# Output images stored whole, and the last pair finished and stored in four groups of chunks

### What does this kernel compute?

```python
xn  = group_norm(x, groups=32, eps=1e-5)              # no affine part
s   = sign(xn)                                        # value of the binary activation
bw  = mean(|w|, per output channel) * sign(w)         # value of the binary weight
y   = conv3x3(s, bw, stride=1, padding=1)             # 128 -> 128 channels
y   = (y - bn_mean) * gamma / sqrt(bn_var + 1e-5) + beta
out = x + (y + xn)
```

### What was edited?

All pairs but the last two store each image in one transfer, after its second group is finished, and the loads of two pairs follow these stores. The last pair but one is stored in two groups as before. The last pair has four groups, of 2, 2, 2 and 1 chunks, in ScalarE's eviction, TensorE's subtraction, VectorE's finish and the stores; its last two groups finish the second image first.

```diff
--- before.py
+++ after.py
@@ -43,6 +43,8 @@
     GR = [(0, 4), (4, 7)]
     G = len(GR)
 
+    GRL = [(0, 2), (2, 4), (4, 6), (6, 7)]
+
     PKR = [(0, 28), (28, 56)]
     PKN = len(PKR)
 
@@ -63,6 +65,12 @@
 
     def there(n):
         return 0 <= n < P
+
+    def groups(n):
+        return GRL if n == P - 1 else GR
+
+    def group_of(n, c):
+        return [lo <= c < hi for lo, hi in groups(n)].index(True)
 
     with ExitStack() as ctx:
         def sb(name, shape, dt=F32):
@@ -158,20 +166,29 @@
             def load(n, h):
                 b = n % NB
                 if n >= NB:
-                    sp.wait_ge(stored[b][h], 16 * G * (n // NB))
+                    sp.wait_ge(stored[b][h], 16 * (n // NB))
                 elif n == NB - 1 and h == 1:
 
                     sp.wait_ge(w_signed, 2)
                     sp.wait_ge(w_turned, 1)
                 sp.dma_start(xt[b][:, h, :], x_v[2 * n + h]).then_inc(x_loaded[b][h], 16)
 
-            def store_first(n, g):
-                lo, hi = GR[g][0] * CHUNK, GR[g][1] * CHUNK
+
+            def store_first(n):
+                sp.wait_ge(top_done, G * (n + 1))
+                sp.dma_start(out_v[2 * n], xt[n % NB][:, 0, :]).then_inc(stored[n % NB][0], 16)
+
+            def store_second(n):
+                sp.wait_ge(bot_done, G * (n + 1))
+                sp.dma_start(out_v[2 * n + 1], xt[n % NB][:, 1, :]).then_inc(stored[n % NB][1], 16)
+
+            def store_first_group(n, g):
+                lo, hi = groups(n)[g][0] * CHUNK, groups(n)[g][1] * CHUNK
                 sp.wait_ge(top_done, G * n + g + 1)
                 sp.dma_start(out_v[2 * n, :, lo:hi], xt[n % NB][:, 0, lo:hi]).then_inc(stored[n % NB][0], 16)
 
-            def store_second(n, g):
-                lo, hi = GR[g][0] * CHUNK, GR[g][1] * CHUNK
+            def store_second_group(n, g):
+                lo, hi = groups(n)[g][0] * CHUNK, groups(n)[g][1] * CHUNK
                 sp.wait_ge(bot_done, G * n + g + 1)
                 sp.dma_start(out_v[2 * n + 1, :, lo:hi], xt[n % NB][:, 1, lo:hi]).then_inc(stored[n % NB][1], 16)
 
@@ -180,21 +197,28 @@
                 load(n, 0)
                 load(n, 1)
 
-            for n in range(0, P + 2, 2):
+            for n in range(-1, P - 1, 2):
                 for m in (n, n + 1):
-                    if there(m - 1):
-                        store_first(m - 1, 1)
-                        store_second(m - 1, 1)
-                    if there(m):
-                        store_first(m, 0)
-                        store_second(m, 0)
-                for m in (n + NB - 1, n + NB):
+                    if 0 <= m < P - 2:
+                        store_first(m)
+                        store_second(m)
+                for m in (n + NB, n + NB + 1):
                     if NB <= m < P:
                         load(m, 0)
                         load(m, 1)
+            for g in range(G):
+                store_first_group(P - 2, g)
+                store_second_group(P - 2, g)
+            for g in range(2):
+                store_first_group(P - 1, g)
+                store_second_group(P - 1, g)
+            for g in range(2, len(GRL)):
+                store_second_group(P - 1, g)
+                store_first_group(P - 1, g)
             for b in range(NB):
                 for h in range(2):
-                    sp.wait_ge(stored[b][h], 16 * G * ((P - 1 - b) // NB + 1))
+                    last = (P - 1 - b) // NB * NB + b
+                    sp.wait_ge(stored[b][h], 16 * (last // NB + (len(groups(last)) if last >= P - 2 else 1)))
 
         @block.gpsimd
         def _(pool):
@@ -303,11 +327,12 @@
                                bias=group[n % 2][:, h, 0:1]).then_inc(signed, 1)
 
             def second(n, g):
-                lo, hi = GR[g]
+                lo, hi = groups(n)[g]
                 act.wait_ge(sums_done, G * n + g + 1)
                 if n >= 1:
-                    act.wait_ge(bot_done, G * (n - 1) + g + 1)
-                    act.wait_ge(top_ready, G * (n - 1) + g + 1)
+                    before = G * (n - 1) + group_of(n - 1, lo) + 1
+                    act.wait_ge(bot_done, before)
+                    act.wait_ge(top_ready, before)
                 act.activation(bot[:, lo * CHUNK:hi * CHUNK].rearrange("o (q m) -> o q m", q=hi - lo),
                                conv[:, lo:hi, 0:CHUNK], ACT.Copy, scale=TICK / (B * UNIT)).then_inc(bot_ready, 1)
 
@@ -322,7 +347,8 @@
                 if there(n + 3):
                     mean(n + 3)
                 if there(n):
-                    second(n, 1)
+                    for g in range(1, len(groups(n))):
+                        second(n, g)
                 if there(n + 2):
                     sign(n + 2, 0)
                     sign(n + 2, 1)
@@ -347,23 +373,23 @@
                     .then_inc(summed, 1)
 
             def sums(n, c):
-                g = [lo <= c < hi for lo, hi in GR].index(True)
+                g = group_of(n, c)
 
                 need = [hi >= min(H, ROWS * (c + 1) + 1) for lo, hi in PKR].index(True) + 1
                 pe.wait_ge(packed, PKN * n + need)
                 if n >= 1:
-                    pe.wait_ge(top_done, G * (n - 1) + g + 1)
+                    pe.wait_ge(top_done, G * (n - 1) + group_of(n - 1, c) + 1)
                 for t in range(TAPS):
                     ky, kx = taps[t]
                     last = pe.matmul(conv[:, c, 0:CHUNK], wT[:, t, :],
                                      pk[n % 2][:, c * ROWS + ky:(c + 1) * ROWS + ky, kx:kx + W],
                                      start=(t == 0), stop=(t == TAPS - 1))
-                if c + 1 == GR[g][1]:
+                if c + 1 == groups(n)[g][1]:
                     last.then_inc(sums_done, 1)
 
             def take_out(n, g):
                 pe.wait_ge(bot_ready, G * n + g + 1)
-                for c in range(*GR[g]):
+                for c in range(*groups(n)[g]):
                     last = pe.matmul(conv[:, c, 0:CHUNK], negb[:, :], bot[:, c * CHUNK:(c + 1) * CHUNK],
                                      start=False, stop=True, skip_group_check=True)
                 last.then_inc(top_ready, 1)
@@ -377,13 +403,18 @@
                     sum_group(n + 1)
                 if there(n):
                     sums(n, 1)
-                if there(n - 1):
+                if n == P:
+                    for g in range(2, len(GRL)):
+                        take_out(n - 1, g)
+                elif there(n - 1):
                     take_out(n - 1, 1)
                 if there(n):
                     sums(n, 2)
+                    if n == P - 1:
+                        take_out(n, 0)
                     sums(n, 3)
                     sums(n, 4)
-                    take_out(n, 0)
+                    take_out(n, 1 if n == P - 1 else 0)
                     sums(n, 5)
                     sums(n, 6)
 
@@ -479,7 +510,11 @@
                     channel_tuples(n + 2)
                 if n == 0:
                     normalization()
-                if there(n - 1):
+                if n == P:
+                    for g in range(2, len(GRL)):
+                        finish_second(n - 1, g)
+                        finish_first(n - 1, g)
+                elif there(n - 1):
                     finish_first(n - 1, 1)
                     finish_second(n - 1, 1)
                 if there(n + 1):
@@ -487,6 +522,9 @@
                 if there(n):
                     finish_first(n, 0)
                     finish_second(n, 0)
+                    if n == P - 1:
+                        finish_first(n, 1)
+                        finish_second(n, 1)
                 if there(n + 1):
                     pack(n + 1, 1)
```

### What does the profiler show before the change?

The page is one execution under the profiler, slowest core; times in us unless marked ns, Lnnn a source line. Parts: engine busy times, 40 slices in busy tenths (PEclk is TensorE's granted clock), DMA queues, the critical chain, the costliest instruction groups (busy, mean ns, idle before and its releaser), DMA issues.

```text
span 527.2 us, 6683 instructions
## 1 busy us (share of the span) xinstructions
PE 482.8 (92%) x2313; PEld 405.3 (77%) x2313; DVE 479.1 (91%) x533; ACT 460.9 (87%) x260; POOL 357.9 (68%) x338
## 2 busy tenths in 40 slices
PE   0089999999999999999999998999999999998993
PEld 0078888888888787878878787887878788787882
DVE  1678999999999999999999998999999998998765
ACT  5899999999998989899898998989899998988620
POOL 1158767777788666668866667876666787666790
PEclk9999999999999999999999999999999999999998
DMA  8999996999999999999999999999999999996556
GB/s 299 426 426 422 369 392 256 398 396 424 424 422 405 422 430 416 426 404 426 422 420 430 406 427 412 413 407 422 426 411 428 406 427 419 418 402 259 244 225 263
DMA packets 28400, 206.54 MB, mean 392 GB/s; under 512 B 3664, under 2 KB 3664, under 8 KB 20176
## 3 DMA queue, kind: packets, MB, share of 16 engines
q1 hardware_dynamic: 27792, 206.12, 95.1%
q10 hardware_dynamic: 576, 0.00, 0.1%
HBM read 103.35 MB, written 102.76 MB: 391 GB/s over the span
## 4 chain that ended last, share of the span: by engine, by line
DVE 38%; DMA 34%; PE 12%; issue 7%; SPq 3%; ACT 3%; POOL 2%; DVEq 1%; ACTq 0%
DMA xt<-in_x_dram 34%; DVE tuples L431 12%; DVE xt L469 11%; PE conv L358 11%; DVE pk L453 7%; DVE xt L461 6%; SPq L166 2%; PE conv L367 1%; ACT s L302 1%; POOL xt L249 1%; SPq L176 1%; DVEq L67 1%; ACT bot L311 1%; ACT junk L290 1%; ACT junk L295 1%
## 5 line engine op out<-in xcount | busy, mean ns | idle before, releaser
L358 PE MATMUL conv<-pk,wT 128*128 128x448 f32 x2016 | 456.5, 380 | 17.3 <-DVE pk L453 9.1
L358 PEld LDWEIGHTS conv<-pk,wT 128*128 128x128 f32 x2016 | 377.6, 189 | 67.7 <-issue 21.8
L249 POOL TENSOR_SCALAR xt<-xt,xscale,xbias 128x1568 f32<-128x1568 f32 x128 | 213.5, 1683 | 121.8 <-DVE pk L453 118.4
L302 ACT ACTIVATE s<-xt,group 128x3136 fp8e4<-128x3136 f32 x64 | 182.8, 2905 | 5.6 <-DVE group L446 5.1
L431 DVE BATCH_NORM_STATS2 tuples<-xt 128x6 f32<-128x448 f32 x224 | 120.2, 609 | 16.7 <-DMA xt<-in_x_dram 16.7
L461 DVE SCALAR_TENSOR_TENSOR xt<-conv,oscale,xt 128x1792 f32<-128x1792 f32 x64 | 116.4, 1819 | 10.3 <-PE conv L367 10.1
L469 DVE SCALAR_TENSOR_TENSOR xt<-bot,oscale,xt 128x1792 f32<-128x1792 f16 x64 | 120.8, 1887 | 0.0
L453 DVE SCALAR_TENSOR_TENSOR pk<-s 128x1568 fp32r<-128x1568 fp8e4 x64 | 114.2, 1786 | 2.1 <-ACT s L302 2.1
L311 ACT ACTIVATE bot<-conv 128x1792 f16<-128x1792 f32 x64 | 93.8, 1466 | 24.1 <-PE conv L358 24.0
L290 ACT ACTIVATE junk<-xt 128x3136 fp8e4<-128x3136 f32 x32 | 90.3, 2821 | 23.2 <-DMA xt<-in_x_dram 21.7
L295 ACT ACTIVATE junk<-xt,chan 128x3136 fp8e4<-128x3136 f32 x32 | 93.0, 2905 | 0.0
(11 more groups left out here) (38 smaller groups left out, 38.3 us busy)
## 6 DMA issues: line engine op xcount, KB each, us to landing
xt<-in_x_dram SPq DMA_DIRECT2D x64, 1568.0 KB, 17.1
out_dram<-xt SPq DMA_DIRECT2D x64, 896.0 KB, 10.5
out_dram<-xt SPq DMA_DIRECT2D x64, 672.0 KB, 11.9
xt<-in_L_conv_weight_dram SPq DMA_DIRECT2D x1, 576.0 KB, 4.8
bn<-in_L_conv_gamma_dram ACTq DMA_DIRECT2D x1, 0.5 KB, 5.0
bn<-in_L_conv_beta_dram ACTq DMA_DIRECT2D x1, 0.5 KB, 9.0
bn<-in_L_conv_bn_mean_dram ACTq DMA_DIRECT2D x1, 0.5 KB, 12.3
bn<-in_L_conv_bn_var_dram ACTq DMA_DIRECT2D x1, 0.5 KB, 15.7
```

Source lines behind the costliest of these rows:

```text
L249: pool.tensor_scalar(part, part, xscale[:, h:h + 1], xbias[:, h:h + 1], ALU.mult, ALU.add)\
L302: act.activation(s[:, h, :, :].rearrange("c h w -> c (h w)"), xt[n % NB][:, h, :], ACT.Sign, saturate=False, scale=-1.0, bias=group[n % 2] ...
L358: last = pe.matmul(conv[:, c, 0:CHUNK], wT[:, t, :], pk[n % 2][:, c * ROWS + ky:(c + 1) * ROWS + ky, kx:kx + W], start=(t == 0), stop=(t = ...
```

### How long did it take before?

| what | before |
|---|---|
| time, median of 3 runs | 528.69 us (528.31 to 529.19) |
| profiled execution: time, span | 529.01 us, 527.2 us |
| busy PE, DVE, ACT, POOL (share of the span) | 92%, 91%, 87%, 68% |
| HBM read, written | 103.35 MB, 102.76 MB |
| mean rate over the span | 391 GB/s |
| SyncE waits for VectorE's first image before a store (L171) | 297.1 us, 64 times |
| SyncE waits for a store to land before a load (L166) | 28.7 us, 20 times |
| chain that ended last, largest shares | DVE 38%, DMA 34%, PE 12% |

### What happened to the run time?

The kernel now needs 2.3% less time.

The changed kernel takes 516.28 us (516.18 to 516.43, 4 runs) against 528.74 us in the same comparison: a ratio of 0.9765, 95% interval 0.9748 to 0.9781, 12.5 us less. Its profiled execution has a span of 514.6 us.

A forecast was written before the change was run, and what follows sets the result against it. Transfers were taken to bound the kernel from about 150 to 440 us, and the chain from last sums to last store the last 30 us. Sum: 528.7 - 8 (middle) - 3 (end) = 517.7 us, range 514.5 to 524.0.

The forecast's parts named there:

- the middle: Loads issued behind the older pair's whole store, about 6 us earlier in each turn of 31 us; 8 us counted.
- the end: After the last sums, one chunk in place of three for eviction, DVE operations and a smaller last store: 3 us saved.
- the loads leave 6 us earlier, with as much ahead of them: In each turn of 31 us, four loads leave about 6 us earlier, two images of stores queued ahead as before.
- the early gap: Stretch of 40 us with a DMA share of 0.88; earlier loads would close it, up to 5 us of transfers.
- way to slower: Whole store holds first group's bytes back about 9 us; queue runs dry, half a microsecond in 15 turns: about 533 us; slower 0.05.
- The larger rows: Store commands fall from 128 to 72; if larger rows help the transfer rate at all, a few us more.
- TensorE as the cap: TensorE's idle time, 3.3% of 290 us or 9.6 us, caps the sum of the gains before the end; 8 counted.

### Why was the prediction right?

The time was 516.28 us where 517.7 us was forecast (514.5 to 524.0); the terms were 8 us for the middle and 3 us for the end. Measured, they are 9.5 us (from 525.76 us with the new end alone, the last pair in four groups, to 516.28 us) and 3.2 us. The sizes held; the reason given for the middle did not. That the 8 us came so close is in good part luck: they were taken as a share of TensorE's idle time, and not from what any of the causes below is worth.

**The main cause.** The last load lands 9.4 us earlier: the statistics on the last image, which wait for it, start at 466.68 us and not at 476.12 us, and with the new end what follows takes some 48 us however the stores of 128 partitions were cut. The largest part of this is the order in the queue. Before, every burst of loads stood behind the newer pair's first group; now that pair's stores go behind the loads. A kernel with the old stores, the old moment of the loads and the new end, in which only the order of these loads and stores in the queue was swapped, took 519.87 us against 525.76 us with the new end alone: 5.9 us from the order. The sense of it is that a transfer in a full queue lands when the bytes ahead of it have been moved, and the change took bytes from ahead of the last load: two images' four of seven chunks, 2 * 4/7 * 1.606 MB (128 * 3136 * 4 bytes an image) = 1.84 MB, 4.4 us at 418 GB/s.

The Trainium skill, DMA: Bandwidth & Descriptors, section "Two DMAs through the same engine are not ordered", says that descriptors in one queue of one DMA engine start in the order given, though they may end otherwise; the swap of the order agrees with its first half, and no run here tests the second.

The rest is what the other steps between the new end alone and the changed kernel are worth, each measured against the one before it: loads 6 us earlier with group stores, 519.87 to 516.83 us, 3.0 us won; the first group held back, to 520.01 us, 3.2 us lost; stores uncut, to 516.28 us, 3.7 us won. With the 5.9 us of the order this is the 9.5 us of the middle. Single executions of the new end alone spread over 3.1 us and those with the loads alone moved over 2.6 us, so each step is sure to about a microsecond.

**The step that failed: the loads leave 6 us earlier, with as much ahead of them, and this closes the early gap.** The first of a burst's four loads does leave earlier, 2.2 us behind the older pair's last store and not 6.1 us. But each load also waits until the store of its buffer has landed, for which SyncE stands 155.3 us in all where it stood 28.7 us, and the last of the four leaves 13.6 us behind that store where it left 12.2 us behind it. So with whole stores the moment hardly counts: with the loads held back to the old moment, and no store added ahead of them, the kernel took 517.10 us, 0.8 us more, which isn't clear of noise. The comparison of what stood ahead went wrong because it looked at one burst, where two images of stores are ahead in both kernels. Counted from the start to the last load, the stores ahead are 54 images now and 55.1 before.

And the early gap did not close: from 60 to 100 us the queue moves 341 GB/s in both kernels, and by 100 us the changed one has moved 0.9 MB less (362 against 371 GB/s), which costs it 2.1 us. Earlier loads do help there when the stores stay in groups: with the loads alone moved it is 373 GB/s from 60 to 100 us. The changed kernel loses that again because the same change holds back the first group's stores: from 50 to 55 us it moves 147 GB/s, where the kernel with group stores and the loads moved has 415. The prediction kept this only as its way to slower and did not take it off the closing of the gap.

**The larger rows, "a few us if they help".** With the same stores at the same moment, each cut by columns into two transfers, the kernel took 520.01 us and moved 423 GB/s from 100 to 440 us; uncut it is 516.28 us and 427 GB/s. That is 3.7 us. Whether it is the row length or the number of commands isn't settled.

**The terms together,** as an account of bytes and rates and not a further proof, for the last load against the new end alone (475.29 us): 4.4 us for the bytes ahead; 427 in place of 419 GB/s, 1.9% of some 370 us, 6.9 us; less the 2.1 us of the early gap: 9.2 us, where 8.6 us were measured. The swap of the order alone gives by the same sum 4.4 + 2.6 (422 GB/s) - 1.9 (363 GB/s early) = 5.1 us, as measured (470.21 us). The rates are rounded to 1 GB/s, about 0.9 us each. Why the order alone lifts the rate from 419 to 422 GB/s isn't shown.

**The way to slower was real, and small.** Holding the first group back does cost: stores cut by columns but both parts held back took 520.01 us, group stores that leave at once 516.83 us, with the same loads ahead and 423 against 422 GB/s later. These 3.2 us were forecast as half a microsecond in each of 15 turns, 7.5 us. In the profiled executions, which lie 5.0 us apart (520.02 and 515.02 us), the loss falls into the first 100 us: 360 against 382 GB/s, 2.2 MB, 5.2 us at 423 GB/s; from 100 to 440 us the queue is full in both. The uncut store gives 3.7 us back, so whole stores are worth about nothing here: the old group stores with the loads moved ahead of them took 516.83 us, as good as the change.

**TensorE as the cap.** Its 9.6 us of idle time, one stretch's 3.3% taken over 290 us, were the limit set for the middle. From 100 to 440 us it was idle 7.0 us (333.04 of 340 us busy), and 2.5 us more from 440 to 500 us; that the whole comes to the same is chance. From 100 to 350 us it now does not pause (50.00 us busy in each 50); from 350 us on it waits for loads again, so the transfers still set the end.

**The end.** Predicted 3 us; the new end alone took 525.76 us against 528.92 us, 3.2 us (2.0 to 3.8 us by the ratio's interval). It is on the path: from the eviction behind the last sums to the last store's issue 2.8 us and not 5.4 us. One chunk did not cost a third of three: 0.54 us against 1.29 us for the eviction, 0.68 us against 1.61 us for VectorE.

### What carries over to other kernels?

Where one queue is full, ask of every load what stands ahead of it, and count it in bytes from the start to the last load: stores that nobody waits for belong behind loads that somebody does. But while the queue runs short of work, a finished part of an image should not wait for the rest of it: that cost 3.2 us here. Look for the instruction that waits for the last load, and see whether what follows it takes a fixed time; then each microsecond by which it lands earlier is one off the end. Cut work finely at the end, where nothing comes after it: that gave 3.2 us here, while stores cut in two by columns on the way cost 3.7 us.

### What was not expected of the hardware?

- Two stores of 64 partitions each are much worse than one of 128 with the same rows: from 55 to 60 us, when they run almost alone, 233 GB/s against 434 at the same DMA share of 1.04, and 534.87 us in all, 18.6 us over the uncut stores. Beside loads, from 100 to 440 us, they had 418 GB/s against 427.
- A full DMA share does not mean one rate: at 1.01 from 100 to 440 us it was 418 GB/s in the kernel before, 422 with the order swapped, 427 with uncut stores.
- Putting a burst of loads back to the older moment, up to 6 us later, cost 0.8 us with whole stores and 3.0 us with group stores (519.87 against 516.83 us).
